# Turning the row maxima of an attention phase on VectorE, with the maxima's four rows made neighbours

## The chip, the core and the metric

One core of a Trainium2 chip runs the whole kernel. The metric is the time of one execution on the device in microseconds; several runs were made, and the median is used. The five engines of a core run their own instruction streams side by side: TensorE (PE in the profile, its weight loads PEld), VectorE (DVE), ScalarE (ACT), GpSimd (POOL) and SyncE (SP), which here issues transfers. They meet at semaphores.

## What is computed

The input `x` has 32 sequences of 375 rows of 256 channels; a decaying mix over 32 taps adds one row, so each sequence has S = 376 rows. Three parts follow one another:

```python
h = tok_ref(x, ...)                              # causal mix over 32 taps, two projections
h = h + attn_ref(layernorm(h), ...)              # 16 heads of 16, causal softmax
h = h + ffn_ref(layernorm(h), ...)               # 2 shared experts, 16 routed, the best two of each row

scores = jnp.einsum('bhqd,bhkd->bhqk', q, k) / jnp.sqrt(jnp.float32(hd))
scores = jnp.where(causal, scores, -jnp.inf)
weights = jax.nn.softmax(scores, axis=-1)
attn = jnp.einsum('bhqk,bhkd->bhqd', weights, v)
```

The change lies in the softmax of the second part: each row of scores has its maximum taken off before the exponential.

## The kernel before

Three phases follow one another: attention (some 1320 us of the profiled execution), routing, and the experts' pages. Only the attention phase is touched. It handles one sequence ("batch") after another, and is a pipeline by hand: in step b the engines mix batch b+3, project and normalise batch b+2 (`front`), take the row maxima of batch b+1 (`maxima`), and compute exponentials and products with the values for batch b (`attend`); the output projection of batch b-1 (`finish`) ends. Steps run from -3 to 32; steps -3 to 0 and the last few lack some of these parts, and the steps between are alike.

A step has 28 units, n = 0 to 27: four groups of seven. Each group is a quarter of the heads, each half (`half`, 0 or 1) two groups. In each unit TensorE computes one bank of scores for the maxima of batch b+1 (lines 577 to 588, with the causal mask added by lines 590 to 602) and one bank of transposed scores for the exponentials of batch b (lines 611 to 623). Three banks go round for the maxima, two for the exponentials: unit n of the exponentials can be scored when ScalarE has done unit n-2. Between units the engines do pieces of the other parts at fixed n; in `step` of each engine stands the order, written by hand, and each engine keeps to it. Two further banks, `bank_dense`, go round among the "dense" products, whose order is the list `names` (line 411): each waits until the one two places ahead has been read.

The maxima go this way. VectorE reduces each bank to negated row maxima in `neg_max` (line 830), queries on partitions, eight heads of a half along the row. The exponentials need them as rows over the queries: the scores are q·k with the contraction over 64 partitions, and four rows of `q_rows` beside the 48 rows of split q hold the maxima's high and low part, against ones in `k_rows`, so the product comes out with the maximum taken off. Before the change `max_T` has TensorE transpose `neg_max` of a half into a dense bank (three transposes against the identity, line 566), after unit 20 for half 0 of the next batch and after unit 5 for half 1 of this one. ScalarE copies the high part (`take_hi`, line 705), VectorE subtracts for the low part (`take_lo`, line 815), and SP writes them into rows 48 and 49 of either 64-row half of `q_rows` by `max_rows` (line 1088), four transfers of one row each. When q of a new batch is loaded into `q_rows` (`rows`, line 1064), two transfers a half copy zero rows over the old maxima (line 1072), since the scores for the maxima use the same rows.

SP's order in a step: max_rows of half 1, the loads of q and k rows of half 0, max_rows of half 0, stores, load of x, the loads of q and k rows of half 1.

Other names that come up: `keep` (line 718) has ScalarE take the products with the values out of their bank; GpSimd joins them (lines 990, 991), VectorE shuffles the sums and inverts them (lines 884, 890). `hid_out` and `norm_stats` (lines 832 and 843) have VectorE make the mixed rows and their moments at n = 2 and 3, `norm_scale` (line 952) has GpSimd make scale and shift of them, and ScalarE's `normalise` (line 710) uses these at n = 6.

Of the kernel before, what the change touches and what calls it, by code (L numbers as in the profile page):

```python
# [24 lines left out]
F32 = mybir.dt.float32  # L25
# [8 lines left out]
P = 128  # L34
# [60 lines left out]
def attention_phase(nc, sem, sh, front, experts, h2_dram, x_sorted, y_sorted, pages_cleared,  # L95
# [7 lines left out]
    ROWS = 3 * sh.HD  # L103

    with ExitStack() as ctx:
# [44 lines left out]
        q_rows = [sb(f"q_rows{p}", [P, 8, S], F32R) for p in range(2)]  # L150
# [3 lines left out]
        maxT = [sb(f"maxT_{s}", [8, 2, S], F32R) for s in ("hi", "lo")]  # L154
# [28 lines left out]
        max_taken = sem("max_taken")  # L183
        exp_scores = sem("exp_scores")
# [42 lines left out]
        with nc.Block() as block:  # L227
# [75 lines left out]

            @block.tensor
            def _(eng):
                eng.wait_ge(idents, 9)
                eng.wait_ge(mix_loaded, MIX_LOADS)
                for i in range(2):
                    for j in range(2):
                        last = eng.transpose(bank[j][:, i * P:(i + 1) * P],  # L310
                                             raw["to"][:, i, j * P:(j + 1) * P], ident[:, :])
                last.then_inc(toT_ps, 1)
                eng.wait_ge(toT_sb, 1)

                for j in range(2):
                    for k in range(2):
# [12 lines left out]
                last.then_inc(bias_ps, 1)  # L329
# [63 lines left out]
        DENSE = 16  # L393

        class Step:
# [81 lines left out]
        with nc.Block() as block:  # L477

            @block.tensor
            def _(eng):  # L480
# [80 lines left out]
                def max_T(st, half, shift):  # L561

                    ps = open_bank(st, f"maxT{half}")
                    eng.wait_ge(max_taken, st.at(shift, GROUPS * UNITS, 2 * UNITS * (half + 1)))
                    for t in range(NT):
                        last = eng.transpose(ps[0:8, t * P:t * P + T[t]], neg_max[0:T[t], t, half, :],
                                             ident[0:T[t], 0:T[t]])
                    close(last)

                def open_max(st, g, u):  # L570
                    n = g * UNITS + u
                    if u == 0 and g % 2 == 0:
                        eng.wait_ge(rows_loaded[(st.b + 1) % 2][g // 2], st.turn(1, 224, 224))
                    if not (st.b + 1 == 0 and isinstance(st.i, int) and n < 3):
                        eng.wait_ge(max_taken, st.at(1, GROUPS * UNITS, n + 1 - units_since_same_bank(n)))
# [86 lines left out]
                def step(st):  # L662
                    for n in range(GROUPS * UNITS):
# [10 lines left out]
                        if n == 5 and st.attend:  # L674
                            max_T(st, 1, 0)
# [8 lines left out]
                        if n == 20 and st.maxima:  # L684
                            max_T(st, 0, 1)
# [12 lines left out]
            def _(eng):  # L698
# [51 lines left out]
                def first_key_rows(st, half):  # L750
# [5 lines left out]
                    for c in range(2):  # L756
                        for n, part in enumerate((0, 1, 0)):
                            eng.dma_start(k_rows[0][64 * c + 16 * n:64 * c + 16 * n + 16, 4 * half:4 * half + 4, :]
                                          .bitcast(F32),
                                          k_flat[part][64 * half:64 * half + 64, c, :].bitcast(F32)  # L760
                                          ).then_inc(rows_loaded[0][half], 16)

                def step(st):
                    opens = isinstance(st.i, int) and st.b == -2
                    for n in range(GROUPS * UNITS):
# [9 lines left out]
                        if n == 5 and st.attend:  # L775
                            take_hi(st, "maxT1", maxT[0][0:8, 1, :], 8)
# [6 lines left out]
                        if st.front and n == 13:  # L783

                            if not (isinstance(st.i, int) and st.b == -2):
                                for h in range(2):
                                    eng.wait_ge(rows_loaded[(st.b + 1) % 2][h], st.turn(1, 224, 224))
# [8 lines left out]
                        if n == 20 and st.maxima:  # L796
                            take_hi(st, "maxT0", maxT[0][0:8, 0, :], 8)
# [5 lines left out]
            def _(eng):  # L803
# [3 lines left out]
                HI = ["maxT1", "nT0", "nT1", "q0", "q1", "k0", "k1", "maxT0", "conv0", "conv1"]  # L807
# [13 lines left out]
                def maxima(st, g, u):  # L821
# [8 lines left out]
                    eng.tensor_reduce(dst, src, AX.X, ALU.max, negate=True).then_inc(max_taken, 1)  # L830

# [60 lines left out]
                def step(st):  # L892
                    for n in range(GROUPS * UNITS):
# [7 lines left out]
                        if n == 6 and st.attend:  # L901
                            take_lo(st, "maxT1", maxT[1][0:8, 1, :], maxT[0][0:8, 1, :], 8)
# [13 lines left out]
                        if n == 21 and st.maxima:  # L916
                            take_lo(st, "maxT0", maxT[1][0:8, 0, :], maxT[0][0:8, 0, :], 8)
# [116 lines left out]
            def _(eng):  # L1034
# [15 lines left out]
                def rows(st, half, name):  # L1050
# [11 lines left out]
                    for c in range(2):  # L1062
                        for n, part in enumerate(order):
                            eng.dma_start(dst[par][64 * c + 16 * n:64 * c + 16 * n + 16, 4 * half:4 * half + 4, :]
# [15 lines left out]
                def max_rows(st, half, shift):  # L1080

                    par = (st.b + shift) % 2
                    _, k = st.product(f"maxT{half}")
                    eng.wait_ge(dense_read, k + 1)
                    for c in range(2):
                        for part in range(2):
                            row_ = 64 * c + ROWS + part
                            eng.dma_start(q_rows[par][row_:row_ + 1, 4 * half:4 * half + 4, :].bitcast(F32),
                                          maxT[part][4 * c:4 * c + 4, half, :].bitcast(F32)).then_inc(max_loaded[par][half], 16)

                def load_experts(st):

                    for h in range(2):
                        eng.wait_ge(rows_loaded[st.b % 2][h], st.turn(0, 224, 224))
# [1194 lines left out]
```

## Time and profile before

| | |
|---|---|
| median of three runs | 2008.19 us (2002.02 to 2008.61) |
| profiled execution | 2011.9 us, of which its span 2010.1 us |
| busy, share of the span | PE 89%, PEld 69%, DVE 70%, ACT 50%, POOL 53% |
| granted TensorE clock, mean | 0.94 |
| PE busy by 40 slices of the span, attention phase | nines from the third slice to the 25th |

The profile's busy share of TensorE counts matmuls whose ends are modelled, so nine tenths do not say that nothing fits in. A row of the timeline gives the start in us from the span's start, the length in us, engine, line, operation, output and inputs, a count where rows were merged, and in square brackets how long the engine had been idle and what ended that.

### The profile page before, as it was taken

The numbers are of one execution on the slowest core, as the hardware profiler recorded it, in microseconds if no ns is written. First come the engines' busy times: TensorE is split into PE (matmuls) and PEld (weight loads), VectorE is DVE, ScalarE is ACT, GpSimd is POOL, SyncE is SP. The second block draws the span as 40 slices with busy tenths as digits, with TensorE's granted clock in tenths as the row PEclk, the third lists the DMA queues.
The fourth block names the chain that finished last, engine by engine and source line by source line (L and its number), as shares of the span: only waits on it lengthen the run. The fifth ranks groups of instructions, "written<-read, shape, count | busy, mean of one in ns | idle before, by whom it ended". The sixth has DMA issues, their size and how long they took to land. (4 is left out here: it accounts for less than half of the span.)

```text
span 2010.1 us, 49812 instructions
## 1 busy us (share of the span) xinstructions
PE 1782.9 (89%) x14801; PEld 1386.5 (69%) x14802; DVE 1413.6 (70%) x3857; ACT 1005.3 (50%) x2112; POOL 1055.9 (53%) x1443
## 2 busy tenths in 40 slices
PE   5899999999999999999999998848989984988883
PEld 4667777777777777777777776446777774977783
DVE  3468788788788788788788787347888872355554
ACT  1156656656656656556556555423443431544441
POOL 4035555555555555555555555525667663266676
PEclk7589999999999999999999999758999997999997
DMA  2434334334334334334334333222333335799997
GB/s 71 73 110 144 117 127 142 118 126 142 120 125 141 120 126 140 120 128 138 120 129 136 122 114 132 67 78 88 119 103 126 111 113 156 232 324 326 322 322 224
DMA packets 214515, 291.09 MB, mean 145 GB/s; under 512 B 44854, under 2 KB 176666, under 8 KB 214426
## 3 DMA queue, kind: packets, MB, share of 16 engines
q1 hardware_dynamic: 178010, 186.11, 30.2%
q0 software_dynamic: 18048, 49.31, 7.6%
q10 hardware_dynamic: 18368, 54.64, 7.1%
q8 instruction: 38, 0.62, 0.1%
q14 instruction: 51, 0.42, 0.1%
HBM read 83.25 MB, written 129.69 MB: 106 GB/s over the span
## 5 line engine op out<-in xcount | busy, mean ns | idle before, releaser
L830 DVE TENSOR_REDUCE neg_max<-bank 120x1 f32<-120x376 f32 (+2 forms) x896 | 521.4, 595 | 214.1 <-PE bank L584 207.1
L739 ACT ACTIVATE probs<-bank 128x376 f32<-128x376 f32 (+2 forms) x896 | 454.6, 522 | 278.2 <-PE bank L618 267.9
L584 PE MATMUL bank<-k_rows,q_rows 64*128 64x128 f32 (+2 forms) x1536 | 424.8, 352 | 34.5 <-ACT probs L739 31.0
L618 PE MATMUL bank<-q_rows,k_rows 64*120 64x120 f32 (+2 forms) x1536 | 395.6, 342 | 3.8 <-ACT probs L739 3.7
L949 POOL TENSOR_SCALAR_AFFINE_SELECT probs<-probs 128x512 f32<-128x512 f32 (+1 forms) x384 | 233.9, 629 | 244.3 <-ACT probs L739 244.3
L601 PE MATMUL bank<-causal,own_row 56*120 56x56 bf16 (+4 forms) x1792 | 308.7, 252 | 11.9 <-DMA k_rows<-k_flat_hi 8.3
L584 PEld LDWEIGHTS bank<-k_rows,q_rows 64*128 64x128 f32 (+1 forms) x1536 | 252.0, 190 | 54.3 <-ACT probs L739 50.0
L2171 POOL DMA_INDIRECT y_got<-y_sorted,p_route x188 | 182.7, 972 | 123.8 <-issue 120.2
L618 PEld LDWEIGHTS bank<-q_rows,k_rows 64*128 64x128 f32 (+1 forms) x1536 | 233.3, 184 | 9.5 <-ACT probs L739 6.6
L1815 POOL DMA_INDIRECT x_sorted<-r_normed,route x188 | 183.5, 976 | 104.0 <-DVE route L1662 51.6
L601 PEld LDWEIGHTS bank<-causal,own_row 64*128 64x128 bf16 (+2 forms) x1792 | 151.7, 116 | 125.2 <-issue 57.7
L654 PE MATMUL bank<-probs,val 128*32 128x376 f32 (+2 forms) x3072 | 196.0, 390 | 2.6 <-POOL probs L949 2.6
L890 DVE RECIPROCAL recip<-sums 128x94 f32<-128x94 f32 x256 | 185.4, 727 | 0.1
L654 PEld LDWEIGHTS bank<-probs,val 128*32 128x32 f32 (+1 forms) x3072 | 89.5, 112 | 99.3 <-issue 74.8
L975 POOL TENSOR_TENSOR attn_raw<-attn_raw,recip 128x376 f32<-128x376 f32 x64 | 63.8, 997 | 142.4 <-DVE recip L890 142.4
L1364 PE MATMUL rbank<-shared_down,r_hidden 128*128 128x256 f32 x376 | 93.7, 392 | 28.1 <-DVE base L1518 28.1
L2129 DVE SCALAR_TENSOR_TENSOR base<-y_got,p_route,base 128x256 f32 (+1 forms) x94 | 41.4, 482 | 108.7 <-DMA y_got<-y_sorted,p_route 108.7
L1002 POOL TENSOR_TENSOR resid<-hid,bias_o 128x256 f32<-128x256 f32 (+1 forms) x96 | 67.7, 733 | 72.4 <-DVE out_rows L874 72.4
L2010 PE MATMUL pbank<-w_gate_up,xT 128*128 x816 | 104.9, 284 | 0.0
L2010 PEld LDWEIGHTS pbank<-w_gate_up,xT 128*128 128x128 f32 x816 | 98.7, 198 | 1.2 <-issue 0.3
L1364 PEld LDWEIGHTS rbank<-shared_down,r_hidden 128*128 128x128 f32 x376 | 68.0, 191 | 41.4 <-DVE base L1518 33.8
L955 POOL TENSOR_SCALAR var_eps<-moments 128x3 f32<-128x3 f32 x32 | 7.4, 233 | 168.3 <-DVE moments L850 168.3
(226 smaller groups left out, 4186.8 us busy)
## 6 DMA issues: line engine op xcount, KB each, us to landing
x_sorted<-zeros ACTq DMA_DIRECT2D x32, 816.0 KB, 4.1
y_sorted<-zeros ACTq DMA_DIRECT2D x32, 816.0 KB, 4.5
x_rows<-x_sorted SPq DMA_DIRECT2D x51, 512.0 KB, 6.5
y_sorted<-p_y_rows SPq DMA_DIRECT2D x51, 512.0 KB, 6.6
q_rows<-q_flat_hi SPq DMA_DIRECT2D x256, 94.0 KB
k_rows<-k_flat_hi SPq DMA_DIRECT2D x248, 94.0 KB
q_rows<-q_flat_lo SPq DMA_DIRECT2D x128, 94.0 KB
out_dram<-base SPq DMA_DIRECT2D x47, 256.0 KB, 4.9
```

The source lines that it names most:

```text
L584: last = eng.matmul(ps[0:T[t], m * w:(m + 1) * w], q[rows, slot, t * P:t * P + T[t]], k[rows, slot, 0:w], start=False, stop=(m == len(head ...
L601: eng.matmul(dst, own_row[group, h, 0:d], causal[group, h, 0:m, first:d], start=(h == 1), stop=False, skip_group_check=True)
L618: last = eng.matmul(ps[0:T[t], m * w:(m + 1) * w], k[64 * c:64 * c + 64, slot, t * P:t * P + T[t]], q[64 * c:64 * c + 64, slot, t * P:S], ...
L654: last = eng.matmul(bank_pv[32 * j:32 * j + 32, t * P:S], val[par][0:kk, t, 4 * (g // 2) + j, 32 * e:32 * e + 32], probs[g % 2][0:kk, j, O ...
L739: eng.activation(probs[g % 2][0:T[t], first:first + len(heads), OFF[t]:OFF[t] + w], bank_exp[n % 2][0:T[t], 0:len(heads) * w].rearrange("k ...
L830: eng.tensor_reduce(dst, src, AX.X, ALU.max, negate=True).then_inc(max_taken, 1)
L890: eng.reciprocal(recip[:, cols], sums[:, cols]).then_inc(recip_done, 1)
L949: eng.affine_select(out=blk, in_=blk, compare_op=ALU.is_ge, fill=0.0, base=0, pattern=[[0, 4], [1, d]], channel_multiplier=-1).then_inc(pr ...
L1364: last = eng.matmul(bank_y[t // 2][:, t % 2 * D:(t % 2 + 1) * D], hidden[c][:, t * P:(t + 1) * P], experts.down[:, c, :], start=(c == 0 an ...
L1815: eng.indirect_dma_start(x_sorted, at, normed[st.b % 4][:, t, :], None)\
L2010: last = eng.matmul(bank_gu[par][:, a * 2 * MR:(a + 1) * 2 * MR], xT[par][a // 2][:, k, a % 2 * P:(a % 2 + 1) * P], routed.gate_up[:, k, e ...
L2171: eng.indirect_dma_start(y_got[ring][:, t, k, :], None, y_sorted, at)\
```

## The change

- VectorE makes the high and low part from `neg_max` itself, into `max_parts` of the half (a copy, then a subtraction), and transposes the 96 columns of that tile in blocks of 32 by 32 into `max_turned`. It does so after maximum 0 for half 1 and after maximum 14 for half 0. Each of the three instructions waits for the one ahead by a semaphore of its own.
- TensorE's `max_T` (six transposes a step), ScalarE's two `take_hi` of it and VectorE's two `take_lo` are gone; the list of dense products has 14 names a step in place of 16.
- The rows of `q_rows` are laid out anew: split q in rows 0 to 47 of the first half and 80 to 127 of the second, so that the maxima's four rows, 62 to 65, are neighbours. One transfer a half clears them instead of two. A row is 384 long instead of 376.
- SP writes the maxima with four transfers a half, one for each block of 32 queries, each of 16 partitions times three pieces of 32 numbers. It waits for the transpose instead of for the low part.
- The new tiles are set to zero once at the start.

```diff
-    ROWS = 3 * sh.HD
+    ROWS = (0, P - 3 * sh.HD)
+    MAX_ROW = P // 2 - 2
+    SPAN = NT * P
...
-        q_rows = [sb(f"q_rows{p}", [P, 8, S], F32R) for p in range(2)]
+        q_rows = [sb(f"q_rows{p}", [P, 8, SPAN], F32R) for p in range(2)]
...
-        maxT = [sb(f"maxT_{s}", [8, 2, S], F32R) for s in ("hi", "lo")]
+        max_parts = [sb(f"max_parts{h}", [P, NT, 32], F32R) for h in range(2)]
+        max_turned = [sb(f"max_turned{h}", [P, NT, 32], F32R) for h in range(2)]
...
-                return (["hid0", "hid1"] * front + ["maxT1"] * attend + ["val0"] * maxima
-                        + ["nT0", "nT1", "q0", "q1", "k0", "k1"] * front + ["maxT0"] * maxima
+                return (["hid0", "hid1"] * front + ["val0"] * maxima
+                        + ["nT0", "nT1", "q0", "q1", "k0", "k1"] * front
...
-                        if n == 5 and st.attend:
-                            max_T(st, 1, 0)
...
-                        if n == 20 and st.maxima:
-                            max_T(st, 0, 1)
...
+                def turn_maxima(st, half, shift):
+
+                    parts = max_parts[half][:, :, 0:16].rearrange("q t (c s m) -> q t c s m", c=2, s=2)
+                    whole = neg_max[:, :, half, :].rearrange("q t (c m) -> q t c m", c=2)
+                    done = st.at(shift, 2, half + 1)
+                    eng.wait_ge(max_taken, st.at(shift, GROUPS * UNITS, 2 * UNITS * (half + 1)))
+                    eng.tensor_copy(parts[:, :, :, 0, :], whole).then_inc(max_hi, 1)
+                    eng.wait_ge(max_hi, done)
+                    eng.tensor_tensor(parts[:, :, :, 1, :], whole, parts[:, :, :, 0, :].bitcast(F32), ALU.subtract)\
+                        .then_inc(max_lo, 1)
+                    eng.wait_ge(max_lo, done)
+                    eng.transpose(max_turned[half][:, :, :].rearrange("q t i -> q (t i)").bitcast(F32),
+                                  max_parts[half][:, :, :].rearrange("q t i -> q (t i)").bitcast(F32)).then_inc(max_turns, 1)
...
+                        if n == 0 and st.attend:
+                            turn_maxima(st, 1, 0)
+                        if n == 14 and st.maxima:
+                            turn_maxima(st, 0, 1)
...
-                        for c in range(2):
-
-                            at, slots = 64 * c + ROWS, slice(4 * half, 4 * half + 4)
-                            eng.dma_start(q_rows[par][at:at + 2, slots, :].bitcast(F32),
-                                          q_rows[par][at + 2:at + 4, slots, :].bitcast(F32)
-                                          ).then_inc(rows_loaded[par][half], 16)
+                        at, slots = MAX_ROW, slice(4 * half, 4 * half + 4)
+                        eng.dma_start(q_rows[par][at:at + 4, slots, 0:S].bitcast(F32),
+                                      q_rows[par][at + 4:at + 8, slots, 0:S].bitcast(F32)
+                                      ).then_inc(rows_loaded[par][half], 16)
...
-                    _, k = st.product(f"maxT{half}")
-                    eng.wait_ge(dense_read, k + 1)
-                    for c in range(2):
-                        for part in range(2):
-                            row_ = 64 * c + ROWS + part
-                            eng.dma_start(q_rows[par][row_:row_ + 1, 4 * half:4 * half + 4, :].bitcast(F32),
-                                          maxT[part][4 * c:4 * c + 4, half, :].bitcast(F32)).then_inc(max_loaded[par][half], 16)
+                    wait_alone(eng, max_turns, st.at(shift, 2, half + 1), passed_sp)
+                    rows_ = q_rows[par][MAX_ROW:MAX_ROW + 4, 4 * half:4 * half + 4, :].bitcast(F32)\
+                        .rearrange("r m (t b i) -> r m t b i", b=4, i=32)
+                    for b in range(4):
+                        eng.dma_start(rows_[:, :, :, b, :], max_turned[half][32 * b:32 * b + 16, :, :].bitcast(F32)
+                                      ).then_inc(max_loaded[par][half], 16)
```

## Rows read from the trace of the kernel before

**Rows 1.** Instructions on the moments, 100 to 1300 us: least, median, most ns; first, last start.

```profile
L955 POOL TENSOR_SCALAR var_eps<-moments x30: 232/232/233, 115.3 to 1204.5; 128x3 f32<-128x3 f32 x30
```

**Rows 2.** Busy us of the engines from 500 to 900 us; clock, DMA share, GB/s.

```profile
core 0: us, PE busy (x) PEld busy (x) DVE busy (x) ACT busy (x) POOL busy (x), PEclk, DMA share, GB/s
500.00:900.00 400.00, 387.79 (x3720) 286.02 (x3719) 322.58 (x688) 245.82 (x521) 208.08 (x307) 1.00 0.39 128
```

**Rows 3.** Who waited for whom, 100 to 1300 us: total us, times, longest us.

```profile
PE bank L584 <- ACT probs L739: 31.0, 93, 1.8
...
ACT normed L714 <- POOL row_shift_by L963: 9.6, 30, 2.1
...
PE bank L584 <- DMA q_rows<-maxT_lo: 3.2, 1, 3.2
```

**Rows 4.** Timeline of one step, units 2 to 9, the chain and the removed transposes.

```profile
524.25 0.69 DVE L830 TENSOR_REDUCE neg_max<-bank 128x2 f32<-128x512 f32 x1 [0.68 <-PE bank L584]
524.85 0.75 DVE L839 TENSOR_TENSOR hid<-bank,bias_mix 128x256 f32<-128x256 f32 x2
...
527.51 0.41 DVE L850 BATCH_NORM_AGGREGATE moments<-stats 128x2 f32<-128x6 f32 x3
527.68 0.20 PEld L566 LDWEIGHTS bank<-ident,neg_max 128*8 128x8 f32 x3 [0.18 <-issue]
528.10 0.13 PEld L601 LDWEIGHTS bank<-causal,own_row 56*120 56x120 bf16 x1 [0.22 <-issue]
...
529.96 0.25 POOL L963 TENSOR_SCALAR row_shift_by<-row_scaled_mean 128x3 f32<-128x3 f32 x1 [0.20 <-POOL row_scaled_mean L961]
530.25 1.58 ACT L714 ACTIVATE normed<-hid,row_shift_by,rstd 128x256 f32<-128x256 f32 x3 [0.28 <-POOL row_shift_by L963]
531.74 0.55 ACT L739 ACTIVATE probs<-bank 120x480 f32<-120x480 f32 x1
532.34 0.39 PE L584 MATMUL bank<-k_rows,q_rows 64*128 64x256 f32 x1 [0.67 <-ACT probs L739]
```

**Rows 5.** Timeline of the step before it, units 18 to 23.

```profile
508.60 0.58 ACT L707 ACTIVATE k_flat_hi<-bank,bias_k 128x376 fp32r<-128x376 f32 x1 [2.11 <-PE bank L494]
...
510.40 0.49 ACT L739 ACTIVATE probs<-bank 128x376 f32<-128x376 f32 x1
...
510.95 0.38 PE L584 MATMUL bank<-k_rows,q_rows 64*128 64x256 f32 x1 [0.16 <-ACT probs L739]
...
513.76 0.01 DVE L884 LOAD_MASK_SELECT sums<-sums_swapped  x1 [1.36 <-POOL sums_swapped L991]
```

**Rows 6.** Timeline of VectorE in the same step, maxima 15 and 19.

```profile
503.15 0.69 DVE L830 TENSOR_REDUCE neg_max<-bank 128x2 f32<-128x512 f32 x1 [0.51 <-PE bank L584]
...
509.07 0.55 DVE L830 TENSOR_REDUCE neg_max<-bank 120x1 f32<-120x376 f32 x1 [2.03 <-PE bank L584]
```

**Rows 7.** Timeline of VectorE before the first step: a copy and one waiting for it.

```profile
20.03 0.43 DVE L378 CAST w_q_hi<-probs 128x512 fp32r<-128x512 f32 x1
20.49 0.69 DVE L379 TENSOR_TENSOR w_q_lo<-probs,w_q_hi 128x512 fp32r<-128x512 f32 x1
```

**Rows 8.** Groups by line over the span: count | busy us, mean ns | idle before.

```profile
L884 DVE STREAM_SHUFFLE sums<-sums_swapped 128x376 f32<-128x376 f32 x64 | 37.7, 589 | 0.3
...
L1583 DVE TENSOR_SCALAR grows<-beyond 128x16 f32<-128x16 f32 x24 | 4.3, 178 | 0.0
```

**Rows 9.** Timeline: SP's clears, half 0's last maxima transfer, unit 0's scores.

```profile
508.38 1.32 SPq L1072 DMA_DIRECT2D q_rows<-q_rows  x2
...
516.20 0.57 SPq L1088 DMA_DIRECT2D q_rows<-maxT_lo  x1
...
520.54 0.32 PE L618 MATMUL bank<-q_rows,k_rows 64*120 64x120 f32 x1
```

**Rows 10.** Transfers by line: count, KB each, median us from issue to landing.

```profile
probs<-in_L_tok_decay_w_dram SPq DMA_DIRECT2D x1, 16.0 KB, 2.6
```

**Rows 11.** Timeline of TensorE in steps -1 and 31.

```profile
93.89 0.79 PE L566 MATMUL bank<-ident,neg_max 128*8 128x128 f32 x3
...
1275.47 0.78 PE L618 MATMUL bank<-q_rows,k_rows 64*128 64x248 f32 x2 [0.85 <-ACT probs L739]
```

More of the change, by code:

```diff
@@ L183, in attention_phase @@
         max_taken = sem("max_taken")
+        max_hi = sem("max_hi")
+        max_lo = sem("max_lo")
+        max_turns = sem("max_turns")
         exp_scores = sem("exp_scores")
@@ L302, in _ @@
                 eng.memset(moments[:, :, :], 1.0)
+                eng.memset(neg_max[:, :, :, :], 0.0)
+                for h in range(2):
+                    eng.memset(max_parts[h][:, :, :].bitcast(F32), 0.0)
             @block.tensor
@@ L392, in attention_phase @@
         LOOP_FROM, LOOPS = 1, (B - 6) // 2
-        DENSE = 16
+        DENSE = 14
         class Step:
@@ L559, in out_rows_ @@
                     by_token(st, f"out{n}", [(0, 1), (2,)][n], attnT, w_o)
[L561 to L568, printed above, removed]
                 def open_max(st, g, u):
@@ L572, in open_max @@
                     if u == 0 and g % 2 == 0:
-                        eng.wait_ge(rows_loaded[(st.b + 1) % 2][g // 2], st.turn(1, 224, 224))
+                        eng.wait_ge(rows_loaded[(st.b + 1) % 2][g // 2], st.turn(1, 208, 208))
                     if not (st.b + 1 == 0 and isinstance(st.i, int) and n < 3):
@@ L757, in first_key_rows @@
                         for n, part in enumerate((0, 1, 0)):
-                            eng.dma_start(k_rows[0][64 * c + 16 * n:64 * c + 16 * n + 16, 4 * half:4 * half + 4, :]
+                            eng.dma_start(k_rows[0][ROWS[c] + 16 * n:ROWS[c] + 16 * n + 16, 4 * half:4 * half + 4, :]
                                           .bitcast(F32),
@@ L774, in step @@
                             clear_pages(st, y_sorted)
-                        if n == 5 and st.attend:
-                            take_hi(st, "maxT1", maxT[0][0:8, 1, :], 8)
                         if n == 5 and st.finish:
@@ L786, in step @@
                                 for h in range(2):
-                                    eng.wait_ge(rows_loaded[(st.b + 1) % 2][h], st.turn(1, 224, 224))
+                                    eng.wait_ge(rows_loaded[(st.b + 1) % 2][h], st.turn(1, 208, 208))
                         if st.front and n in (13, 14):
@@ L795, in step @@
                             take_hi(st, f"k{j}", k_flat[0][:, j, :], bias=bias_k[:, j:j + 1])
-                        if n == 20 and st.maxima:
-                            take_hi(st, "maxT0", maxT[0][0:8, 0, :], 8)
                         if st.mix and n in (24, 25):
@@ L806, in _ @@
                 HALF_1_AT, HALF_0_AT = (10, 11, 12, 13, 16), (22, 24, 25, 26, 27)
[L807 removed]
+                HI = ["nT0", "nT1", "q0", "q1", "k0", "k1", "conv0", "conv1"]
                 def take_lo(st, name, dst, hi, rows=P, bias=None):
@@ L900, in step @@
                                 norm_stats(st)
-                        if n == 6 and st.attend:
-                            take_lo(st, "maxT1", maxT[1][0:8, 1, :], maxT[0][0:8, 1, :], 8)
+                        if n == 0 and st.attend:
+                            turn_maxima(st, 1, 0)
+                        if n == 14 and st.maxima:
+                            turn_maxima(st, 0, 1)
                         if st.finish and n in HALF_1_AT:
@@ L915, in step @@
                             take_lo(st, f"k{j}", k_flat[1][:, j, :], k_flat[0][:, j, :], bias=bias_k[:, j:j + 1])
-                        if n == 21 and st.maxima:
-                            take_lo(st, "maxT0", maxT[1][0:8, 0, :], maxT[0][0:8, 0, :], 8)
                         if st.attend and n in HALF_0_AT:
@@ L1063, in rows @@
                         for n, part in enumerate(order):
-                            eng.dma_start(dst[par][64 * c + 16 * n:64 * c + 16 * n + 16, 4 * half:4 * half + 4, :]
+                            eng.dma_start(dst[par][ROWS[c] + 16 * n:ROWS[c] + 16 * n + 16, 4 * half:4 * half + 4, 0:S]
                                           .bitcast(F32),
@@ L1082, in max_rows @@
                     par = (st.b + shift) % 2
-                    _, k = st.product(f"maxT{half}")
-                    eng.wait_ge(dense_read, k + 1)
-                    for c in range(2):
-                        for part in range(2):
-                            row_ = 64 * c + ROWS + part
-                            eng.dma_start(q_rows[par][row_:row_ + 1, 4 * half:4 * half + 4, :].bitcast(F32),
-                                          maxT[part][4 * c:4 * c + 4, half, :].bitcast(F32)).then_inc(max_loaded[par][half], 16)
+                    wait_alone(eng, max_turns, st.at(shift, 2, half + 1), passed_sp)
[4 more added lines that the diff above has]
+                                      ).then_inc(max_loaded[par][half], 16)
                 def load_experts(st):
                     for h in range(2):
-                        eng.wait_ge(rows_loaded[st.b % 2][h], st.turn(0, 224, 224))
+                        eng.wait_ge(rows_loaded[st.b % 2][h], st.turn(0, 208, 208))
                     eng.wait_ge(dense_read, st.read_before("val1"))
```

## The prediction

> **What bounds the kernel now.** I read the tile view of the moments first, because it gives the rhythm: one instruction per step, thirty of them, first at 115.3 us and last at 1204.5 [rows 1]. So 29 periods take 1089.2 us and a step takes 37.56 us. Whatever this change does must show in that number or in the few steps at either end. The busy times of a long stretch come next [rows 2]: TensorE is busy for 388 of 400 us at the full granted clock (1.00, its 2.4 GHz level). That looks like an engine from which any removed work is gained. It is not quite so, and the waits say why [rows 3]: TensorE waited for ScalarE's exponentials 93 times, three in each of 31 steps, and ScalarE waited for GpSimd's row_shift_by in each of 30 steps. A step is a loop of TensorE stretches joined by passages in which another engine's chain ends last. The question is on which side of those passages the removed instructions lie.
>
> The timeline of one step answers it. First passage, unit 2 to unit 9 [rows 4]: VectorE idles 0.68 us until TensorE has scored unit 2 (524.25), then works without a gap through maximum 2, hid0, maximum 3, hid1 and the norm statistics (last moments begin at 527.51); GpSimd makes row_shift_by (529.96); ScalarE, which waited 0.28 us for it, normalises (530.25) and computes the exponentials of unit 7 (531.74 to 532.29); TensorE, idle 0.67 us, scores unit 9 at 532.34. Second passage, unit 18 to 22 [rows 5]: ScalarE waits 2.11 us for the second key product (508.60), then does that copy, an exponential, keep, and the exponentials of unit 20 (510.40 to 510.89), and TensorE, after 0.16 us, scores unit 22 at 510.95. Both chains begin on a TensorE product that lies ahead of the removed work.
>
> **The change, part by part.**
>
> TensorE, removed: max_T twice a step. For half 1 the three weight loads begin at 527.68 after 0.18 us of idle, and the next scores load at 528.10 [rows 4], so the block takes 528.10 - 527.50 = 0.60 us. It stands after unit 5, inside the first passage: TensorE then reaches unit 9 0.6 us sooner and waits there 0.67 + 0.6 = 1.3 us. The one for half 0 stands after unit 20, inside the second passage; I price it the same, and the 0.16 us at unit 22 becomes about 0.76. Cost on the path before: nothing; so gain nothing. What hides it is the chain; with the chain gone each would be worth 0.6 us a step.
>
> ScalarE, removed: take_hi of maxT, once after the exponentials of unit 5, once after those of unit 20. The first lies ahead of a normalisation that waits for GpSimd anyway (30 of 30 steps) [rows 3]; the second lies behind the exponentials that TensorE waits for [rows 5]. Gain nothing. VectorE, removed: take_lo of maxT at units 6 and 21. The second is followed by a wait of 1.36 us for GpSimd's sums_swapped (513.76) [rows 5]; the first by a wait for TensorE's unit 7. Gain nothing.
>
> VectorE, added: a copy and a subtraction of 24 columns and a 32-by-32-block transpose of 96 columns, each behind the other by a semaphore. A copy that the next instruction waits for ends at 20.46 and that next one starts at 20.49: 0.03 us [rows 7]. A 16-column operation takes 0.178 us; I take 0.18 for the two small ones [rows 8]. No transpose is in the trace. Its bounds are 0.18 (the small operation) and 0.589 (the shuffle of 376 columns) [rows 8]; on the line between these two, 96 columns give 0.178 + 80 x 0.00114 = 0.27, which I take, as it is nearer the small one in size. Sum 0.18 + 0.03 + 0.18 + 0.03 + 0.27 = 0.69 us. Instructions that do not wait begin about 0.09 us before the one ahead ends (524.25 + 0.69 = 524.94 against 524.85) [rows 4], so what follows is pushed by 0.69 - 0.09 = 0.60.
>
> The Trainium skill prices a VectorE transpose of 128x128 bf16 at 311 ns (VectorE: DVE Perf Modes, section The three transpose paths); by that, as an estimate, the push would be 0.64. No row here shows it.
>
> For half 1 this stands after maximum 0, ahead of the very chain of the first passage. The room there is the 0.68 us that maximum 2 waits for TensorE plus the same 0.09: 0.77 [rows 4]. A push of 0.60 fits: no slip. With the transpose at 0.589 the push is 0.92 and the slip 0.15 us a step, 29 x 0.15 = 4.4 us; that is the upper bound, the lower is none. For half 0 it stands after maximum 14, with 0.51 us until maximum 15 finds its scores and 2.03 us before maximum 19 [rows 6]. At most some 0.1 us passes on to the query copies, and the 2.03 us swallow it. The banks that maxima 0 and 1 free are taken again by units 3 and 4, which TensorE reaches only behind the two hid products; SP comes to the query rows a little later and catches up with the clear that it saves.
>
> SP: one clear per half instead of two. The two took 1.32 us of issue [rows 9], so 0.66 us less a half, with half 0's maxima transfers queued behind it. max_rows now waits for max_turns instead of dense_read; SP comes to that wait after its row loads, many microseconds after the turn, so nothing queued behind it (rows of q, load_x, store) is held longer. The transfers now have 48 pieces of 128 bytes each instead of four long rows. The last of half 0 is issued at 516.20 and first needed by unit 0 at 520.54 [rows 9]: 4.34 us, 5.0 with the saved clear. A load of 16 KB in 128-byte pieces landed in 2.6 us [rows 10]; it bounds one of 6 KB from above. So it fits; gain nothing. The bound the other way, if each of the four issues took twice its time of about 0.6 us, still leaves 5.0 - 2.4 = 2.6 us.
>
> Here a rule of the skill speaks against the change: DMA: Bandwidth & Descriptors, section Specifications, wants 512 bytes a piece for line rate and says that smaller ones are read, modified and written. The landing row above shows no such loss at 128 bytes; by the rule the last transfer lands late, which is rival C.
>
> The ends of the phase: three steps have no such cover. In step -1 TensorE runs at its 1.2 GHz level and the three transposes take 0.79 us with no wait beside them [rows 11]: 0.8. In step 30 TensorE waits 3.2 us for the maxima's rows [rows 3], which SP issues one clear sooner: 0.7. In step 31 it waits 0.85 us for exponentials behind the removed ScalarE copy [rows 11]: I take 0.7 of it. Together 2.2 us, bounds 0 and 3.
>
> **How the numbers follow.** The profiled execution took 2011.9 us for a span of 2010.1; it gives 2011.9 - 2.2 = 2009.7. The median of the runs is 2008.19 (2002.02 to 2008.61), 3.7 below it, so on its scale 2006. Half a per cent, 10 us, is about what can be told from no change.
>
> *Forecast, 0.74:* no period change, 2006 us, between 2003 and 2013 with the turn's upper bound and the end terms; the runs' own spread adds some microseconds below.
>
> *Rival A, the freed TensorE time comes through, 0.13.* For it: 388 of 400 us busy [rows 2], and stalls of only 0.16 us at unit 22, where a shift of the neighbouring work could open the gate. Against it: both gates end on other engines' chains in every step. If only half 1 came through, 2006 - 29 x 0.6 = 1989; both, 1971.
>
> *Rival B, the turn becomes the bound, 0.08.* It is in VectorE's line ahead of maximum 2, hid and the moments; from a push of 0.77 us each further 0.1 costs 29 x 0.1 = 2.9 us. To be slower by 10 us the turn must push 1.12 us, twice my sum; 2018 or more. For it: no row shows a transpose. Against it: even the 376-column price gives 0.92.
>
> *Rival C, the 128-byte rows land late, 0.05.* It decides from 5.0 us after the last issue; at three times the row's 2.6 us, 2.8 us late, 29 x 2.8 = 81 us more, 2087. Against it: the 2.6 us themselves.
>
> That the change does what it says but to no use is the forecast itself: the maxima are ready earlier and SP comes no sooner to them. Faster is A, 0.13; slower B and C, 0.13; the rest within. The range 1996 to 2014 leaves out A, C and the far part of B, and some of the spread of runs.
>
> **What would show it.** Right: the moments' spacing stays 37.5 to 37.6 us; the idle before maximum 2 shrinks from 0.68 to about 0.1 but still ends on TensorE; TensorE's idle before unit 9 grows to about 1.3 us and before unit 22 to about 0.7; ScalarE's wait for row_shift_by grows to about 0.7. Wrong by B: no idle before maximum 2, and moments later against unit 2. Wrong by C: TensorE waits for a transfer of max_turned at unit 0. Wrong by A: a period below 37 us with no longer stall at units 9 and 22.

## The result and the profile after

The changed kernel is slower: the ratio of its time to the kernel before is 1.0297 (95% interval 1.0268 to 1.0325). The median of ten runs is 2090.28 us (2057.43 to 2102.44), against 2007.86 (2002.02 to 2011.22) in as many runs of the kernel before; the ratio leaves out runs over 1.5% above a kernel's fastest, which are six of the ten here; by the medians it would be 1.041. The profiled execution took 2066.5 us, its span 2064.7, 54.6 us more than before. Within the kernel after, a run's time goes with its mean granted clock: 2057.43 us at 0.920, 2102.44 at 0.896.

The tile view of the moments gives the rhythm again (duration in ns, first and last start in us):

```profile
L962 POOL TENSOR_SCALAR var_eps<-moments x30: 230/230/232, 115.2 to 1264.2; 128x3 f32<-128x3 f32 x30
```

It answers to [rows 1]: (1264.2 - 115.2) / 29 = 39.62 us a step, 2.06 more than 37.56, 59.7 us over 29 steps. The busy times of stretches of the kernel after (us of the stretch, busy us of each engine with the number of instructions, granted TensorE clock, DMA share, GB/s) show of which kind these are:

```profile
core 0: us, PE busy (x) PEld busy (x) DVE busy (x) ACT busy (x) POOL busy (x), PEclk, DMA share, GB/s
500.00:900.00 400.00, 375.92 (x3463) 273.90 (x3460) 312.13 (x696) 229.02 (x472) 197.28 (x293) 0.94 0.41 122
...
383.00:390.50 7.50, 6.22 (x71) 4.57 (x70) 5.85 (x17) 5.26 (x12) 4.36 (x9) 1.00 0.48 95
390.50:397.30 6.80, 6.80 (x46) 3.50 (x44) 4.07 (x9) 2.82 (x7) 1.98 (x3) 0.50 0.61 247
397.30:420.00 22.70, 21.65 (x201) 16.30 (x200) 17.36 (x38) 13.61 (x29) 10.56 (x15) 1.00 0.30 86
...
420.47:462.70 42.23, 39.80 (x346) 28.85 (x345) 31.06 (x70) 22.98 (x48) 19.61 (x29) 0.88 0.38 115
500.55:538.33 37.78, 35.32 (x345) 26.18 (x344) 30.89 (x71) 22.53 (x48) 19.60 (x29) 1.00 0.43 128
```

In the stretch of [rows 2] TensorE is now less busy (376 us against 388) and its granted clock is 0.94, not 1.00. The three rows below it lie in one step: for 6.8 us the clock was at its lower level (0.50, 1.2 GHz), at its upper (2.4 GHz) ahead of that and behind. The last two rows are whole steps, each from one maximum of unit 0 to the next: with 10.2 us at the lower clock 42.23 us, with none 37.78. Between 150 and 1250 us there are 18 such stretches, 119 us together, and each begins 0.5 to 2.4 us behind the end of TensorE's idle time ahead of unit 9. The kernel before has none there.

Who waited for whom (us in total, times, longest), from 100 to 1300 us, in the order of [rows 3]:

```profile
PE bank L585 <- ACT probs L736: 67.1, 121, 2.4
...
ACT normed L711 <- POOL row_shift_by L970: 25.9, 30, 2.8
```

Both waits more than doubled. The timeline of one step of the kernel after, units 0 to 9 and 14 to 22, answers to [rows 4, 5]:

```profile
500.71 0.99 POOL L982 TENSOR_TENSOR attn_raw<-attn_raw,recip 128x376 f32<-128x376 f32 x1 [0.50 <-DVE recip L897]
...
501.09 0.64 DVE L831 CAST max_parts<-neg_max 128x24 fp32r<-128x24 f32 x1
501.77 0.18 DVE L833 TENSOR_TENSOR max_parts<-neg_max,max_parts 128x24 fp32r<-128x24 f32 x1
501.99 0.28 DVE L836 STREAM_TRANSPOSE max_turned<-max_parts 128x96 f32<-128x96 f32 x1
502.19 1.25 DVE L823 TENSOR_REDUCE neg_max<-bank 128x2 f32<-128x512 f32 x2
...
508.60 1.58 ACT L711 ACTIVATE normed<-hid,row_shift_by,rstd 128x256 f32<-128x256 f32 x3 [0.81 <-POOL row_shift_by L970]
...
510.69 0.38 PE L585 MATMUL bank<-k_rows,q_rows 64*128 64x256 f32 x1 [1.41 <-ACT probs L736]
...
517.98 0.17 DVE L831 CAST max_parts<-neg_max 128x24 fp32r<-128x24 f32 x1
...
526.91 0.38 PE L585 MATMUL bank<-k_rows,q_rows 64*128 64x256 f32 x1 [0.46 <-ACT probs L736]
```

TensorE idles 1.41 us ahead of unit 9 (0.67 before) and 0.46 ahead of unit 22 (0.16). The turn at unit 0 holds VectorE from 501.09 to 502.19, 1.10 us; maxima 1 and 2 then run without a gap. Its copy took 0.64 us at unit 0, where it ended as GpSimd's product did (501.73 against 501.70), and 0.17 us at unit 14, where GpSimd stood idle.

### The profile page after: what moved, and what is told of

Read it like the earlier page. It is cut to its first block and busy times, and to the rows that moved or that the text cites. A ratio compares the mean times of both kernels' runs of the same rounds, so it can differ in the third digit from the quotient of the medians.

```text
span 2064.7 us, 49314 instructions
## 1 busy us (share of the span) xinstructions
PE 1797.2 (87%) x14609; PEld 1391.5 (67%) x14610; DVE 1431.2 (69%) x3985; ACT 991.1 (48%) x2048; POOL 1055.0 (51%) x1446
## 5 line engine op out<-in xcount | busy, mean ns | idle before, releaser
L585 PE MATMUL bank<-k_rows,q_rows 64*128 64x128 f32 (+2 forms) x1536 | 432.7, 359 | 69.8 <-ACT probs L736 67.9
L619 PE MATMUL bank<-q_rows,k_rows 64*120 64x120 f32 (+2 forms) x1536 | 403.1, 351 | 3.1 <-ACT probs L736 3.0
L585 PEld LDWEIGHTS bank<-k_rows,q_rows 64*128 64x128 f32 (+1 forms) x1536 | 258.3, 196 | 99.5 <-ACT probs L736 97.0
L619 PEld LDWEIGHTS bank<-q_rows,k_rows 64*128 64x128 f32 (+1 forms) x1536 | 240.8, 191 | 8.7 <-ACT probs L736 5.8
L602 PEld LDWEIGHTS bank<-causal,own_row 64*128 64x128 bf16 (+2 forms) x1792 | 158.5, 121 | 125.5 <-issue 55.4
L655 PE MATMUL bank<-probs,val 128*32 128x376 f32 (+2 forms) x3072 | 216.8, 421 | 2.6 <-POOL probs L956 2.6
L655 PEld LDWEIGHTS bank<-probs,val 128*32 128x32 f32 (+1 forms) x3072 | 94.8, 119 | 114.2 <-issue 95.0
```

The source lines that it names most:

```text
L585: last = eng.matmul(ps[0:T[t], m * w:(m + 1) * w], q[rows, slot, t * P:t * P + T[t]], k[rows, slot, 0:w], start=False, stop=(m == len(head ...
L602: eng.matmul(dst, own_row[group, h, 0:d], causal[group, h, 0:m, first:d], start=(h == 1), stop=False, skip_group_check=True)
L619: last = eng.matmul(ps[0:T[t], m * w:(m + 1) * w], k[64 * c:64 * c + 64, slot, t * P:t * P + T[t]], q[64 * c:64 * c + 64, slot, t * P:S], ...
L655: last = eng.matmul(bank_pv[32 * j:32 * j + 32, t * P:S], val[par][0:kk, t, 4 * (g // 2) + j, 32 * e:32 * e + 32], probs[g % 2][0:kk, j, O ...
```

## The experiments

Theory 1: less work on TensorE made its idle time ahead of unit 9 longer, and behind such a time the granted clock falls for some microseconds. Rival 2: the push on VectorE bounds the step. Rival 3: the rows, their places or their small pieces, cost the time. Steps at one clock are counted from one maximum of unit 0 to the next.

**TensorE's time filled with unused work.** To the changed kernel, at units 5 and 20:

```diff
+def fill(st, name):
+    ps = open_bank(st, name)
+    for t in range(NT):
+        eng.transpose(ps[0:8, t * P:t * P + T[t]], ident[0:T[t], 0:8], ident[0:T[t], 0:T[t]])
...
+if n == 5 and st.attend and st.maxima:
+    fill(st, "val0")
...
+if n == 20 and st.maxima and st.finish:
+    fill(st, "out0")
```

> The changed kernel, with six transposes of constants a step put back on TensorE at units 5 and 20, where the maxima's transposes stood; their product is not used. Theory 1 (the granted clock falls because TensorE idles longer ahead of unit 9): the idle time there goes back to 0.7 us, no stretch at the lower clock between 130 and 1250 us, a step 37.8 us in place of 39.6, about 2012 us. Rival 2 (VectorE's turn bounds the step): the step stays at 39 us or more, 2070 to 2100 us. Rival 3 (the rows in pieces of 128 bytes, or their new places, cost the time): also 2070 to 2100 us.

Measured: 2019.6 us, ratio 1.0071 (1.0045 to 1.0097). A stretch, and one wait ahead of unit 9, of this kernel:

```profile
150.00:1150.00 1000.00, 962.52 (x9199) 706.25 (x9199) 814.53 (x1813) 596.69 (x1240) 515.50 (x765) 0.99 0.43 128
```

```profile
457.75 0.38 PE L591 MATMUL bank<-k_rows,q_rows 64*128 64x256 f32 x1 [0.82 <-ACT probs L746]
```

More work on TensorE took 70 us off the median, 45 by the ratios (0.0226 of 2003 us). The causes of rivals 2 and 3 are still in this kernel, so that neither makes the loss by itself. A step at full clock takes 37.8 us; the idle time came back to 0.82, not to 0.7, and five steps between 150 and 1240 us still have 3.4 us at the lower clock; at 1.6 us each that is the 8 us over the expected 2012.

**The turn alone.** To the kernel before, into tiles that nobody reads (turn_maxima is the change's own function):

```diff
+if n == 0 and st.attend:
+    turn_maxima(st, 1, 0)
+if n == 14 and st.maxima:
+    turn_maxima(st, 0, 1)
```

> The kernel before, with the turn on VectorE added at units 0 and 14 into tiles that nobody reads; the transposes on TensorE, the two rounds and the transfers stay as they were. It prices the turn alone. Theory 1: the clock stays at full between 130 and 1250 us; the copy of 24 columns takes 0.64 us beside GpSimd at unit 0 and 0.17 us at unit 14, the step is 0.2 to 0.3 us longer, 2013 to 2018 us. Rival 2: 2070 to 2100 us. Rival 3: as before, 2006 to 2010 us.

Measured: 2020.22 us, ratio 1.0076 (1.0056 to 1.0096). Its timeline at a unit 0 and unit 9:

```profile
487.60 1.00 POOL L1002 TENSOR_TENSOR attn_raw<-attn_raw,recip 128x376 f32<-128x376 f32 x1 [0.49 <-DVE recip L913]
487.98 0.66 DVE L847 CAST max_parts<-neg_max 128x24 fp32r<-128x24 f32 x1
...
497.61 0.39 PE L593 MATMUL bank<-k_rows,q_rows 64*128 64x256 f32 x1 [0.85 <-ACT probs L748]
```

The turn costs what theory 1 gave it, 0.24 us a step at full clock (37.8), and 0.18 more idle time ahead of unit 9, behind which five steps have 3.4 us at the lower clock; the expectation missed those. This kernel sends the maxima as long rows, the filled one in pieces of 128 bytes, and both take the same time.

**The rows' places alone.** The kernel before with the new places and the single clear:

```diff
-    ROWS = 3 * sh.HD
+    ROWS = (0, P - 3 * sh.HD)
+    MAX_ROW = P // 2 - 2
...
-    row_ = 64 * c + ROWS + part
+    row_ = MAX_ROW + 2 * c + part
```

> The kernel before, with the new places of the rows alone (rows 0 to 47, 62 to 65, 80 to 127, one clearing transfer a half); maxima turned on TensorE as before. Theories 1 and 2: no difference, 2002 to 2012 us. Rival 3 (the places cost time): a good part of the 80 us, 2040 us or more.

Measured: 2007.08 us, ratio 1.0009 (0.9997 to 1.0022). No difference; with the two runs above rival 3 falls.

**Idle time from another cause.** The kernel before, its TensorE and VectorE work untouched:

```diff
+eng.tensor_tensor(unused_pow[:, :], var_eps[:, :], minus_half[:, :], ALU.pow)
 eng.tensor_scalar(shift_by[:, :], scaled_mean[:, :], -1.0, None, ALU.mult).then_inc(shift_done, 1)
```

> The kernel before, with one more power of 128x3 (0.89 us) on GpSimd ahead of row_shift_by, into a tile that nobody reads. Nothing is taken from TensorE and nothing added to VectorE; only the chain that ends in front of unit 9 is 0.9 us later, so that TensorE idles there about 1.5 us in place of 0.67. Theory 1: the clock falls as in the changed kernel, a step of 39.5 us or more, 2070 to 2120 us. Rival 4 (an idle time costs only its length): 30 times 0.9 us, about 2035 us, with the clock full.

Measured: 2058.83 us, ratio 1.027 (1.025 to 1.029). Timelines of GpSimd and TensorE, then stretches of the same step and the next:

```profile
353.06 0.85 POOL L964 TENSOR_TENSOR unused_pow<-var_eps,minus_half 128x3 f32<-128x3 f32 x1 [0.18 <-POOL row_scaled_mean L962]
...
356.36 0.38 PE L585 MATMUL bank<-k_rows,q_rows 64*128 64x256 f32 x1 [1.52 <-ACT probs L740]
```

```profile
358.20:361.60 3.40, 3.40 (x29) 1.46 (x28) 2.63 (x7) 1.27 (x4) 0.84 (x2) 0.50 0.97 391
...
385.55:424.06 38.51, 36.43 (x352) 26.82 (x351) 30.48 (x66) 23.16 (x50) 20.41 (x30) 1.00 0.38 126
```

Idle time alone, with nothing taken from TensorE, brings the lower clock, in every second step: those take 40.0 us, the others 38.51, which is the 0.9 us of the chain. Rival 4 gave 2035 us and falls. The time is 11 us under the least that theory 1 expected, since only every second step is hit.

**Which place.** The fill at unit 5 alone, then at unit 20 alone:

```diff
-if n == 20 and st.maxima and st.finish:
-    fill(st, "out0")
```

> The changed kernel with the three transposes of constants at unit 5 alone; the place at unit 20 stays empty, so that TensorE idles 0.85 us ahead of unit 9 and 0.46 and 0.19 us ahead of units 22 and 21. Theory 1 with the idle ahead of unit 9 as the one that lowers the clock: 2012 to 2025 us, about as with both places filled. Theory 1 with every idle time counting: more steps with a stretch at the lower clock, 2025 to 2060 us.

```diff
-if n == 5 and st.attend and st.maxima:
-    fill(st, "val0")
```

> The changed kernel with the three transposes of constants at unit 20 alone; TensorE idles 1.3 to 1.4 us ahead of unit 9 and 0.16 us ahead of unit 22. Theory 1 with the idle ahead of unit 9 as the one that lowers the clock: a stretch of 3.4 us at the lower clock in every second step or oftener, as in the run with the late row_shift_by (idle 1.5 us), a step of 38.5 us or more, 2040 to 2090 us. If the idle ahead of unit 22 were what lowers it: the clock stays full and the step is 37.6 to 37.8 us, 2005 to 2015 us.

Measured: 2018.47 us, ratio 1.0066 (1.0046 to 1.0087), with unit 5 filled; 2065.86 us, 1.0287 (1.0252 to 1.0322), with unit 20 filled. So the 0.46 us ahead of unit 22 do no harm that can be told, and the time ahead of unit 9 carries all of it. Steps that hold the full clock take 37.8 us in both kernels, so the length of the step is not what lowers it: with 0.8 to 0.9 us of idle time ahead of unit 9 three steps between 150 and 1250 us have a stretch at the lower clock, with 1.25 to 1.5 us 21 steps do.

**The copy in another form.** In the filled kernel, the copy of 24 columns as a sum with zeros:

```diff
-eng.tensor_copy(parts[:, :, :, 0, :], whole).then_inc(max_hi, 1)
+none = zeros[:, 0:8 * NT].rearrange("q (t c m) -> q t c m", t=NT, c=2)
+eng.tensor_tensor(parts[:, :, :, 0, :], whole, none, ALU.add).then_inc(max_hi, 1)
```

> The run with transposes of constants at units 5 and 20, and the copy of the 24 maxima on VectorE written as an addition of zeros. Theory A (the copy at unit 0 takes 0.64 us because it does not run beside GpSimd's product of 128x376; a two-operand form, as the subtraction with 0.18 us, does): about 0.2 us in place of 0.66, idle ahead of unit 9 back near 0.67 us, a step 37.55 us, no stretch at the lower clock, 2000 to 2008 us, so 12 to 18 us under the run with the copy. Rival (every VectorE operation on these tiles waits there, or the time is the unit's first access): the first operation stays at 0.6 us, 2014 to 2022 us.

Measured: 2020.22 us, ratio 1.0081 (1.0052 to 1.0109). Its timeline at a unit 0:

```profile
525.39 0.99 POOL L993 TENSOR_TENSOR attn_raw<-attn_raw,recip 128x376 f32<-128x376 f32 x1 [0.50 <-DVE recip L908]
525.77 0.65 DVE L842 TENSOR_TENSOR max_parts<-neg_max,zeros 128x24 fp32r<-128x24 f32 x1
```

The sum ends with GpSimd's product too (526.42 against 526.38). The rival was right that another form does not help. That it is the wait for GpSimd, not a first access, the run with the turn at unit 6 shows further down.

**Needed work in the gaps.** The changed kernel (with the sum with zeros), its two products with the band moved from units 24 and 25:

```diff
-if n in (24, 25) and st.mix:
-    conv(st, n - 24)
+if n in (5, 20) and st.mix:
+    conv(st, n // 20)
...
-if st.mix and n in (24, 25):
-    take_hi(st, f"conv{n - 24}", mixed[0][:, n - 24, :])
+if st.mix and n in (5, 20):
+    take_hi(st, f"conv{n // 20}", mixed[0][:, n // 20, :])
```

> The changed kernel with work that is needed put where the transposes stood: the two products with the band, 0.96 us each, go from units 24 and 25 to units 5 and 20 (their rounding on ScalarE to 5 and 20, the remainder on VectorE to 6 and 21), and the copy is written as an addition of zeros. Theory 1: idle ahead of unit 9 about 0.3 us, none ahead of unit 22, clock full, and now the 1.2 us a step that the transposes took come through: a step of 36.2 to 36.8 us, 1960 to 1985 us. If the step is bound elsewhere (VectorE, or the chain to unit 9, without the clock): 37.5 us or more, 2000 us or more.

Measured: 1961.02 us, ratio 0.9776 (0.9747 to 0.9806); it beats both kernels. A stretch and a unit 9:

```profile
150.00:1150.00 1000.00, 977.65 (x9542) 732.79 (x9538) 850.28 (x1913) 616.07 (x1307) 541.46 (x803) 1.00 0.47 134
```

```profile
516.13 0.38 PE L585 MATMUL bank<-k_rows,q_rows 64*128 64x256 f32 x1 [0.31 <-ACT probs L736]
```

A step takes 36.0 to 36.2 us at full clock, below the 36.2 to 36.8 expected: 1.5 under before, of which 1.2 are the transposes.

**The same move without the change.** The band products at units 5 and 20 of the kernel before, the maxima still on TensorE:

```diff
 max_T(st, 1, 0)
+if n == 5 and st.mix:
+    conv(st, 0)
...
 max_T(st, 0, 1)
+if n == 20 and st.mix:
+    conv(st, 1)
```

> The kernel before with the two band products at units 5 and 20, and the maxima still turned on TensorE. It prices the move of the products without the change. If the idle times ahead of units 9 and 22 (0.66 and 0.16 us) are filled and the 1.2 us of the transposes still stand on TensorE: 36.8 to 37.2 us a step, 1975 to 1995 us, so that the change with the products moved is worth about 0.9 us a step more. If the move alone brings all of it: 36.1 us, 1957 to 1965 us.

Measured: 2038.13 us, ratio 1.0151 (1.0117 to 1.0185), 38.7 us a step, slower where both expectations were faster. Its timeline at units 5 and 6:

```profile
499.68 0.53 DVE L819 TENSOR_TENSOR maxT_lo<-bank,maxT_hi 8x376 fp32r<-8x376 f32 x1
...
500.26 0.39 PE L502 MATMUL bank<-w_v_hi,normedT_hi 128*128 128x256 f32 x1 [1.09 <-DVE maxT_lo L819]
```

The dense products take two banks in turn. With maxT1, conv0 and val0 behind one another, val0 waits 1.09 us until VectorE has read maxT1, and out0 in the same way 0.81 us for maxT0. So the gain of the kernel above belongs to the two edits together: the change frees the turns of the banks that the moved products use.

**The turn out of the way.** First the kernel with the moved products, then the changed kernel alone (both with the sum with zeros); the turn stands behind the other work of unit 6:

```diff
-if n == 0 and st.attend:
-    turn_maxima(st, 1, 0)
...
+if n == 6 and st.attend:
+    turn_maxima(st, 1, 0)
```

> The run with the two band products moved, and half 1's turn on VectorE moved from unit 0 to the end of unit 6, where VectorE idled 1.42 us. Theory A (the first operation of the turn waits at unit 0 until GpSimd's product of 128x376 has ended, and that pushes the chain to unit 9): the chain from maximum 2 starts sooner, the idle of 0.3 us ahead of unit 9 shrinks, a step of 35.7 to 36.0 us, 1950 to 1961 us; the first operation takes 0.2 to 0.7 us at unit 6, by how it falls against GpSimd's masks. Rival (TensorE's own work is the bound now): 36.05 us a step, 1957 to 1965 us.

> The changed kernel with half 1's turn at the end of unit 6 in place of unit 0; no work put back on TensorE. VectorE's push ahead of maximum 2 is gone, so that the chain to unit 9 runs as in the kernel before. Theory 1 (less work on TensorE ahead of unit 9 is enough, whatever VectorE does): idle there 1.2 to 1.3 us, stretches at the lower clock stay in about every second step, 38.5 to 39.5 us a step, 2040 to 2085 us. Rival 2 (the push is what costs): 37.5 us a step, the clock full, 2003 to 2012 us.

Measured with the moved products: 1965.44 us, ratio 0.9785 (0.974 to 0.9829), a step of 36.0 to 36.1 us: no gain, as the rival said, so the push no longer sets that step. Its timeline at unit 6 tells what the turn waits for:

```profile
517.33 1.81 POOL L957 TENSOR_SCALAR_AFFINE_SELECT probs<-probs 120x480 f32<-120x480 f32 x3
```

```profile
517.31 0.17 DVE L832 TENSOR_TENSOR max_parts<-neg_max,zeros 128x24 fp32r<-128x24 f32 x1
517.52 0.48 DVE L834 TENSOR_TENSOR max_parts<-neg_max,max_parts 128x24 fp32r<-128x24 f32 x1
518.03 0.28 DVE L837 STREAM_TRANSPOSE max_turned<-max_parts 128x96 f32<-128x96 f32 x1
```

Here the first operation began ahead of GpSimd's masks and took 0.17 us; the second, 0.18 us elsewhere, began beside the first of the three masks that the row merges (by itself 0.64 us, to 517.97) and took 0.48, to 518.00. The transpose ran at 0.28 us beside the next. So the copy and the two-operand forms waited for GpSimd's product or its mask, and the transpose did not wait for a mask. Not every GpSimd operation holds them up. With the turn at unit 6 and nothing on TensorE, the first operation began and ended inside GpSimd's power for `rstd` and took 0.17 us:

```profile
488.58 0.89 POOL L967 TENSOR_TENSOR rstd<-var_eps,minus_half 128x3 f32<-128x3 f32 x1 [0.21 <-POOL var_eps L963]
...
489.24 0.17 DVE L832 TENSOR_TENSOR max_parts<-neg_max,zeros 128x24 fp32r<-128x24 f32 x1
```

The Trainium skill (SBUF — State Buffer, section SBUF: two separate sides) says that VectorE and GpSimd hold a pair of ports by an exclusive lock, and names operations with two inputs in SBUF among those that need it. The trace agrees for the product and the mask; for the power of 128x3 it does not, and there the measurement decides.

Measured with the turn at unit 6 and nothing on TensorE: 2023.82 us (2007.86 to 2036.91), ratio 1.0104 (1.0049 to 1.016). Of its profiled execution, the fastest of the four, stretches and a unit 9:

```profile
500.00:900.00 400.00, 376.68 (x3663) 279.28 (x3666) 324.65 (x729) 239.49 (x497) 208.20 (x307) 1.00 0.43 128
900.00:1000.00 100.00, 94.21 (x871) 68.48 (x864) 78.14 (x178) 58.02 (x120) 47.82 (x73) 0.93 0.41 123
```

```profile
492.31 0.38 PE L585 MATMUL bank<-k_rows,q_rows 64*128 64x256 f32 x1 [1.18 <-ACT probs L736]
```

Neither expectation held. At full clock the step is 37.6 us, as rival 2 has it; the clock fell in two steps after the third in this execution, and oftener in the other three, whose mean granted clock was 0.941 to 0.929 against 0.946. So the push acts twice: by its 0.24 us, and by taking the idle time ahead of unit 9 from some 1.2 to between 1.27 and 1.42 us, with which the clock falls in 18 of 28 steps. How so small a difference does that is not shown.

**Both undone.** The fill at units 5 and 20 and the turn at unit 6 (with the sum with zeros):

> The changed kernel with both suspected causes undone: transposes of constants at units 5 and 20 on TensorE, and half 1's turn at the end of unit 6 in place of unit 0. Theory 1 with the push of unit 0 as its second part: idle of 0.67 us ahead of unit 9, no stretch at the lower clock, 37.55 us a step, so the time of the kernel before less some 2 us at the ends, 1998 to 2008 us. If anything else of the change costs time (the rows in pieces of 128 bytes, SP's one clear, the turn at unit 14): 37.7 us a step or more, 2012 us or more.

Measured: 2004.4 us, ratio 0.9982 (0.9965 to 1.0). A stretch and a unit 9:

```profile
150.00:1150.00 1000.00, 968.22 (x9309) 712.79 (x9302) 814.94 (x1838) 603.91 (x1255) 520.39 (x773) 1.00 0.43 129
```

```profile
493.52 0.38 PE L591 MATMUL bank<-k_rows,q_rows 64*128 64x256 f32 x1 [0.62 <-ACT probs L746]
```

With the new rows, the small pieces, the one clear and the turn at unit 14 all in place, TensorE is as busy as before and the clock full. Nothing else of the change costs time that can be told. The four ratios side by side: 1.0297 with neither undone, 1.0071 with TensorE filled, 1.0104 with the turn moved, 0.9982 with both. So the push alone costs 0.7%, the missing work alone 1.0%, and the two together 3.0%, more than their sum.

## Why the prediction was wrong

**The step that failed** is "Cost on the path before: nothing; so gain nothing. What hides it is the chain". The chain did hide the 0.6 us: with the turn at unit 6 a step at full clock is no shorter than before (37.6 us), and TensorE's idle time ahead of unit 9 is 1.18 us; the push makes it 1.27 to 1.42, so that the forecast's 1.3 was met in part by luck. But the longer idle time was booked at nothing, and it lowered the clock. Of the 59.7 us, the push at full clock is 29 x 0.24 = 7; the rest, some 53, goes with the 119 us at the lower clock, in which about half of the time is lost (3.4 us lengthen a step by 1.6, 10.2 by 4.4). None of the three rivals priced this; C's 2087 us is near the median by chance, for its mechanism did not occur. The Trainium skill (TensorE: Matmul & The Clock Gate, section HAM oscillation — how this bites in real kernels) tells of a kernel whose TensorE waits for a transfer in each pass and starts every next pass at the lower clock; the trace agrees that waits in a loop lower the clock, here idle times of 1.3 to 1.5 us, and not in every step.

**The period** was to stay at 37.5 to 37.6 us and came out at 39.62. The stretch of [rows 2] had the clock at 1.00 with TensorE 97% busy; that the one hung on the other was not asked.

**VectorE's push** was put at 0.60 us, at most 0.92, and was 1.10. The subtraction (0.18) and the transpose (0.28 against 0.27) came out as taken. The copy was mis-sized: 0.64 at unit 0 against 0.18, since it waits there for GpSimd, which the row it was priced by [rows 8] does not show. With room for 0.77 us [rows 4] the slip should have been 0.33; it was 0.24. The idle time ahead of maximum 2 went to nothing, which was the forecast's own sign for rival B; B's mechanism was real: by its length it is a tenth of the loss, but as it also lengthens the idle time ahead of unit 9, taking it away (turn at unit 6) leaves 1.0104 of 1.0297.

**Right were** ScalarE's wait for row_shift_by (0.81, forecast 0.7) and the price of the transfers. TensorE waited once, 1.7 us, for the turned maxima. Rows of SP in the kernel after, the single clear and four transfers of the maxima, answer to [rows 9]:

```profile
503.31 0.71 SPq L1077 DMA_DIRECT2D q_rows<-q_rows  x1
...
508.01 2.79 SPq L1092 DMA_DIRECT2D q_rows<-max_turned  x4
```

The clear saves 0.61 us of issue (0.66 taken), and each transfer issues in 0.7. What the Trainium skill says of pieces under 512 bytes (DMA: Bandwidth & Descriptors, section Specifications) would have shown as rival C; no run here shows such a loss. **At unit 22** the idle time was to be 0.7 and was 0.46, with 0.19 more ahead of unit 21: the right sum in two places. **The ends**, 2.2 us, can't be told: from the last moments to the end of the span it takes 797.6 us (turn at unit 6) to 805.6 (kernel before), 800.5 in the changed kernel, and the two kernels with the moved products, whose ends are nearly alike, differ by 4.1 (800.1 and 804.2).

**Rival A**, with 1971 us for both halves, shows what was on the table: with work that is needed in the gaps the 1.2 us a step come through, at 1961 us.

## What to carry to other kernels

Idle time of TensorE is not free in a kernel that holds the full clock: before work is taken off it, look at the wait that will grow and at the granted clock beside it, and put needed work into that place (here two products from a later unit, 1961 us against 2090). A small VectorE operation on SBUF tiles is priced beside what GpSimd runs at that place, not by its mean elsewhere (here 0.64 us beside a product of 128x376, 0.17 without). Moving work into a gap needs the banks' turns too: the same move was a gain with the change and a loss without it.

## What the runs showed of the hardware

A single idle time of 1.5 us in a step of 38.5 lowered the clock in every second step for 3.4 us, with TensorE busy 95% of the time between. In steps of 37.8 us at full clock, 1.25 to 1.5 us did so in 18 and 21 of some 28 steps (kernel after; unit 20 filled) and 0.8 to 0.9 us in three to five; in steps of 37.6 us, 0.6 to 0.7 us in none (kernel before; both undone). So a longer idle time did not always lower it for longer: the 1.5 us in every step went with 55 us at the lower clock between 150 and 1250 us, the kernel after with 119.

The stretches come in a fixed rhythm. In the kernel after, 3.4, 6.8, 6.8 and 10.2 us in four steps behind one another, then two steps at full clock, begin three times, at 312.0, 550.9 and 789.8 us, 239 us apart; in the kernel before with the turn added, single stretches of 3.4 us begin 266 us apart from 309.3 us on. What decides that, and why at 1.18 us one execution has two such steps and others more, these runs leave open.
